# Head experts of a four-layer gated block: bias as rows of the first product, gate exponents placed ahead of the stack's eviction, new order tables

**Profile.** How to read it: one execution, slowest core, us unless ns; L and a number is a source line. 1 busy time by engine, 2 the same in 40 slices (tenths; PEclk the granted TensorE clock), 3 DMA queues, 4 the chain that set the end, 5 groups by cost and what they waited for, 6 DMA issues and landing times.

```text
span 269.4 us, 5282 instructions; the slowest of 8 cores (262.0 to 269.4 us)
## 1 busy us (share of the span) xinstructions
PE 222.8 (83%) x1938; PEld 161.1 (60%) x1938; DVE 181.4 (67%) x610; ACT 135.3 (50%) x287; POOL 91.3 (34%) x127
## 2 busy tenths in 40 slices
PE   2868986999999989978336899789988777997996
PEld 2645664999998745634115566578975553543444
DVE  5757957297547898789967587867856347457513
ACT  2348932664354648645135567632112025569972
POOL 4824675999924039703311000000001020113420
PEclk9999999799899999999756599999998557589999
DMA  6729940159930020000000000000000000000000
GB/s 159 224 71 310 290 170 0 51 178 351 333 101 7 1 80 0 2 0 5 0 0 0 0 2 4 0 0 2 0 2 0 1 0 0 2 0 4 1 2 19
DMA packets 5785, 16.00 MB, mean 59 GB/s; under 512 B 640, under 2 KB 3328, under 8 KB 5120
## 3 DMA queue, kind: packets, MB, share of 16 engines
q1 hardware_dynamic: 5760, 15.67, 18.5%
HBM read 14.35 MB, written 0.13 MB: 54 GB/s over the span
## 4 chain that ended last, share of the span: by engine, by line
PE 55%; DVE 17%; ACT 11%; DMA 5%; issue 4%; POOL 3%; SPq 3%; DVEq 0%; POOLq 0%; ACTq 0%
PE ps L695 6%; PE ps L709 5%; PE ps L609 5%; PE ps L777 5%; DMA pack_l<-in_l 4%; PE ps L849 4%; PE ps L575 4%; ACT rl L982 3%; PE ps L623 3%; DVE ps L1243 3%; PE ps L667 3%; SPq L1564 3%; PE ps L764 3%; PE ps L836 3%; PE ps L596 2%
## 5 line engine op out<-in xcount | busy, mean ns | idle before, releaser
L430 POOL TENSOR_TENSOR rstd<-vare,minus_half 128x1 f32<-128x1 f32 x20 | 11.4, 570 | 124.3 <-DVE vare L1209 115.5
L982 ACT ACTIVATE rl<-ps,nm 128x256 f32<-128x256 f32 x96 | 38.7, 476 | 16.4 <-DVE nm L1243 13.4
L609 PE MATMUL ps<-pack_first,rl 128*128 128x128 f32 x192 | 31.0, 290 | 8.0 <-ACT rl L982 7.2
L609 PEld LDWEIGHTS ps<-pack_first,rl 128*128 128x128 f32 x192 | 21.4, 144 | 17.8 <-ACT rl L982 14.5
L1243 DVE CUSTOM_DVE_ANT_0 ps<-ps,pack_mask 128x256 f32<-128x256 f32 x64 | 25.4, 450 | 2.8 <-PE ps L596 2.7
L1089 ACT ACTIVATE pT<-ps,pack_ffn 128x512 f32<-128x512 f32 x32 | 21.0, 692 | 6.8 <-PE ps L836 6.6
L1258 DVE COPY pT<-ps 128x512 f32<-128x512 f32 x24 | 16.5, 687 | 8.4 <-PE ps L609 8.4
L1025 ACT ACTIVATE pT<-ps,log_alpha 128x512 f32<-128x512 f32 x18 | 12.4, 691 | 17.7 <-PE ps L709 17.7
L709 PEld LDWEIGHTS ps<-xT,pack_l 128*128 128x128 f32 x144 | 20.5, 205 | 1.0
L1320 DVE SCALAR_TENSOR_TENSOR pT<-pT,rl 128x512 f32<-128x512 f32 x18 | 13.4, 759 | 10.4 <-ACT rl L1026 7.5
L709 PE MATMUL ps<-xT,pack_l 128*128 128x128 f32 x144 | 20.3, 287 | 0.0
(11 more groups left out here) (245 smaller groups left out, 450.3 us busy)
## 6 DMA issues: line engine op xcount, KB each, us to landing
pack_ffn<-in_ffn SPq DMA_DIRECT2D x1, 3140.0 KB, 19.3
pack_l<-in_l SPq DMA_DIRECT2D x3, 1024.0 KB, 10.6
pack_l<-in_l SPq DMA_DIRECT2D x3, 512.0 KB, 7.9
pack_lora<-in_lora SPq DMA_DIRECT2D x1, 1536.0 KB, 10.5
kS<-kp SPq DMA_DIRECT2D x36, 32.0 KB
pack_ffn<-in_ffn SPq DMA_DIRECT2D x1, 768.0 KB, 15.6
pack_att<-in_att SPq DMA_DIRECT2D x1, 641.0 KB, 14.9
pack_att<-in_att SPq DMA_DIRECT2D x1, 576.0 KB, 6.1
```

Of the source, the lines that this page charges most:

```text
L609: last = pe.transpose(bank(rot[n % 2], k * T, T), rl[h][:, n % 2, k * P:(k + 1) * P], W["ident"])
L982: ins = act.activation(rl[h][:, n % 2, k * S:(k + 1) * S], bank(rot[n % 2], k * S, S), ACT.Exp, bias=nm[h][:, g, j + k:j + k + 1], scale=- ...
```

**Starting point.**

- time, median of 3 runs: 268.76 us (268.18 to 270.28)
- profiled execution, its own time: 271.17 us
- its span, slowest core (5): 269.4 us (cores 262.0 to 269.4)
- granted TensorE clock, that core: 0.899 of full speed
- busy: PE, DVE, ACT, POOL: 83%, 67%, 50%, 34%

**Reference program.**

```python
def _L3_ffn_ref(x, Wm, bm, expert_emb, W1, b1, W2, b2, Wo, bo):
    H, E, K = (8, 16, 2)          # HD = 16, I = 64
    h = x @ Wm + bm
    t = h.reshape(bs * L_ * H, HD)
    logits = t @ expert_emb
    w = jax.nn.softmax(logits, axis=-1)
    topw, topi = jax.lax.top_k(w, K)
    hmid = jax.nn.gelu(jnp.einsum('td,edi->tei', t, W1) + b1, approximate=False)
    eo = jnp.einsum('tei,eio->teo', hmid, W2) + b2
    sel = jnp.take_along_axis(eo, topi[:, :, None], axis=1)
    comb = (sel * topw[:, :, None]).sum(axis=1)
    out = comb.reshape(bs, L_, d)
    return out @ Wo + bo
...
x = x + jnp.tanh(g_ffn[3]) * _L3_ffn_ref(_layernorm(x, axis=-1), ...)
```

**Change tried.** The bias `b1` leaves the Gelu. Three rows of `w1`, in a segment that was zero, hold it; `less` lets the program cut them into bf16 parts as it does the weights, and `bias_row` puts ones into the matching rows of the stack at both evictions. In the order of each half, VectorE makes logits, maxima and differences before it evicts the second bank of the stack, and ScalarE takes the exponents before it evicts the first. The tables of POOL, PE, ACT and DVE are new over their whole length (shown here in part).

```diff
-                  "f3_h", "f3_stack", "f3_exp", "f3_gT_0", ...
+                  "f3_h", "f3_exp", "f3_stack", "f3_gT_0", ...
@@ ORDER (POOL, PE, ACT, DVE: all rows differ) @@
     "ACT": (
-        "p3 a2 b2 a b p a b a2 b2 a3 b3 a4 b4 a4 b5 p a b2 p a2 b p b a2 b2 a4 b2 a11 b8 a3 b3 a4 p a b3 a2 b a2 b "
...
-        "a3 b a2 b a b2 a b a9 b a b a6 b a4 b3 a b2 a2 b5 a4 b8 a2 b2 a2 b6 a b2 a b5 "
+        "p3 a2 b2 a b a b a2 b2 a3 b3 a4 b4 a p b a b a b a b2 p a b a b p a b2 a3 b a b a2 b p b a6 b a2 b a2 b a "
...
+        "b a b2 a b3 a b2 a2 b3 a b a2 b3 a2 b3 a b2 a3 b a2 b a b2 a2 b a9 b2 a5 b4 a2 b a b a5 b5 a2 b a2 b4 a b "
+        "a b2 a2 b7 a b3 a b5 "
@@ ScalarE, head_experts @@
                     act.activation(qf[h][:], bank(b0, 0, T), ACT.Identity, bias=W["l3_bm"]).then_inc(...)
-                    yield from stacked(3)
                     yield
                     act.wait_ge(*part_of(h, "f3_lgm"))
                     act.activation(gates[h][:].rearrange("p h e -> p (h e)"), oh[h][:, 0, :], ACT.Exp)\
                        .then_inc(sem(f"layer_act_{h}"), 1)
+                    yield
+                    act.wait_ge(*of(h, "stack_ps", 2 * 3 + 1))
+                    act.activation(qS[h][:, 0:4, :].rearrange("p j t -> p (j t)"), bank(b0), ACT.Identity, bias=W["bias_row"])\
+                       .then_inc(sem(f"layer_act_{h}"), 1)
...
-                        act.activation(hid3[h][:, k % NPB, :], bank((b0, b1)[k % 2]), ACT.Gelu,
-                                       bias=W["l3_b1"][:, k % NEP:k % NEP + 1]).then_inc(sem(f"e_act_{h}"), 1)
+                        act.activation(hid3[h][:, k % NPB, :], bank((b0, b1)[k % 2]), ACT.Gelu)\
+                           .then_inc(sem(f"e_act_{h}"), 1)
@@ VectorE @@
-                def stacked(n):
+                def parts_of_q():
                     yield from split(step, dve, qp[h][:], qf[h][:], qrest[h][:])
                     dve.engine_nop().then_inc(sem(f"q_parts_{h}"), 1)
+
+                def second_stack(n):
                     yield
                     dve.wait_ge(*of(h, "stack_ps", 2 * n + 2))
-                    dve.tensor_copy(qS[h][:, 4:8, :].rearrange("p j t -> p (j t)"), bank(b1)).then_inc(sem(f"stacked_{h}"), 1)
+                    to = qS[h][:, 4:8, :].rearrange("p j t -> p (j t)")
+                    if n < 3:
+                        ins = dve.tensor_copy(to, bank(b1))
+                    else:
+                        ins = dve.tensor_scalar(to, bank(b1), W["bias_row"], None, ALU.add)
+                    ins.then_inc(sem(f"stacked_{h}"), 1)
@@ VectorE, attention @@
-                    yield from stacked(a)
+                    yield from parts_of_q()
+                    yield from second_stack(a)
@@ VectorE, head_experts @@
-                    yield from stacked(3)
+                    yield from parts_of_q()
                     lg, g, m = y[h][:].rearrange("p (r e) -> p r e", e=E3), gates[h], mx8[h]
                     yield
                     dve.wait_ge(*part_of(h, "f3_lg"))
...
                     dve.tensor_tensor(oh[h][:, 0, :].rearrange("p (r e) -> p r e", e=E3), lg,
                                       m[:, :, 0:1].to_broadcast([P, H3, E3]), ALU.subtract).then_inc(sem(f"layer_dve_{h}"), 1)
+                    yield from second_stack(3)
                     for r in range(H3):
                         ins = dve.max_index(ix8[h][:, r, :], m[:, r, :], lg[:, r, :])
@@ layout @@
+    w1[1, -1, 0:NPART] = I["L3_ffn_b1"].reshape(E3 * I3)
+    less[1, -1, 1, 0:1] = less[1, -1, 2, 0:2] = -1.0
     w1[:, 0:NSEG] = I["L3_ffn_W1"].transpose(1, 0, 2).reshape(HP, 1, DH, E3 * I3)
...
-    o["l3_b1"] = I["L3_ffn_b1"].reshape(NEP, P).T
+    o["bias_row"] = np.zeros((P, 1), f)
+    o["bias_row"][P - DH:P - DH + NPART] = 1.0
```

More of the change, by code:

```diff
@@ L95 @@
                   *attention_steps(2)[1], "l3_q", "l3_exp", "l3_pT",
-                  "f3_h", "f3_stack", "f3_exp", "f3_gT_0", "f3_gT_1", "f3_gT_2", "f3_gT_3"),
+                  "f3_h", "f3_exp", "f3_stack", "f3_gT_0", "f3_gT_1", "f3_gT_2", "f3_gT_3"),
     "layer_dve": ("f1_qx", "f1_y", "f1_qh", "l3_max", "l3_p", "l3_head", "f3_lgm", "f3_gate"),
@@ L112 @@
     "POOL": (
-        "p a b a p b p49 b p a p23 a2 p a p b3 p7 a3 p a b3 a b a b2 a b a3 b a b2 a4 b3 a2 b4 "
+        "p a b a b p49 b p a p24 a2 p a p2 b p b p b p4 a2 p a2 b3 a2 b3 a b a3 b2 a b3 a2 b a2 b a2 b3 "
     ),
     "PE": (
[5 rows of a table removed]
[6 rows of a table added]
     ),
     "ACT": (
[3 rows of a table removed]
[4 rows of a table added]
     ),
     "DVE": (
[5 rows of a table removed]
[7 rows of a table added]
     ),
@@ L1614 @@
     "l3_wi": (P, DK3), "l3_wo": (P, 8, P), "l3_wm": (P, P), "l3_bm": (P, 1), "l3_emb": (P, P), "l3_w1": (P, E3 * I3),
-    "less": (P, 2), "l3_b1": (P, NEP), "l3_w2": (P, NEP, 32), "l3_fo": (P, 2, P),
+    "less": (P, 2), "bias_row": (P, 1), "l3_w2": (P, NEP, 32), "l3_fo": (P, 2, P),
 }
@@ L1630 @@
     "ffn2": ("l2_w1", "l2_w3", "l2_w2", "l2_wg", "l2_bias2"),
-    "ffn3": ("l3_wm", "l3_bm", "l3_emb", "less", "l3_b1", "l3_w2", "l3_fo"),
+    "ffn3": ("l3_wm", "l3_bm", "l3_emb", "less", "bias_row", "l3_w2", "l3_fo"),
     "l3_w1": ("l3_w1",),
```

**Effect.** The edit saved 2.6% of the run time.

| | before | after |
|---|---|---|
| time, median of 4 runs | 269.52 us (268.18 to 270.73) | 262.05 us (261.1 to 263.77) |
| ratio | | 0.9742, interval 0.9695 to 0.979 |
| profiled execution, own time | 271.17 us | 262.42 us |
| spans of the cores | 262.0 to 269.4 us | 256.3 to 260.6 us |
| busy PE, DVE, ACT (slowest core) | 222.8, 181.4, 135.3 us | 213.2, 178.0, 131.8 us |

The account below looks back on a forecast made before the run. After x of the third attention, a relay between engines in each half, then TensorE, was taken to set the time. Sum: 268.8 - 2.9 - 0.5 - 0.5 + 0.5 = 265.4 us, range 261.8 to 269.3.

Parts of the forecast that it names:

- I take 2.9 us off half a's chain: Half a, stack eviction to first Gelu: maxima, exponents and most of the table load fit under stack products, saving 2.9 us.
- I count about 0.5 us here: Half b's same steps: both 1.28 us table loads stay but start sooner, while TensorE builds b's stack; about 0.5 us saved.
- The clock term: TensorE's tail, at granted clock 0.50 in 228 to 236 us: filled earlier, it may regain the clock earlier; about 0.5 us.
- The biases cost nothing: Bias rows in the stack's product: rows of a product that runs anyway, evictions and Gelus of the same size; no cost.
- The collisions: Head experts of both halves: what the two halves take from each other, 0.5 us added to the time.
- The rival for a slower end: New tables put a TensorE gap into a dense stretch, clock falls to 0.50, 271 us; slower by over 1%: 0.09.

**Why the direction of the forecast held, and which terms did not.**

The forecast was 265.4 us, 3.4 us less than the 268.8 us it started from; measured were 262.05 us against 269.52 us, 7.5 us less. The direction held for the reason given: the gates' work left the chain behind the stack. The size came out at twice the forecast.

**The main cause.** The kernel went from 269.5 to 262.05 us because in each half of the head experts the logits, maxima, differences and exponents now run ahead of the evictions that wait for the stack, for the most part while TensorE still builds it, and because the order tables of VectorE, ScalarE and TensorE are made for that. The tables gave nothing without the steps. With the old order of steps and everything else of the change kept, the kernel took 269.81 us (ratio 1.0025, 0.9987 to 1.0064). The new tables with the old steps and without the bias rows gave 269.52 us (0.9992). The new steps under the old tables throughout were not run. So the gain belongs to the pair, and how it divides is open. Of the step order VectorE's part counts: with ScalarE's part alone undone the kernel took 262.86 us. The tables of the stages ahead can be the old ones (263.06 us).

**"I take 2.9 us off half a's chain" was mis-sized.** On core 0, where half a's last norm began at 214.38 us before and 214.47 us after, its first Gelu came only 1.4 us earlier. The eviction, the maxima and the exponents did leave the chain, but the 1.28 us table load, most of which was to lie under the stack products, lies behind them. In ScalarE's queue a copy for half b (L1074) stands ahead of the load; it waits for a transpose that TensorE makes behind the stack, so the load began at 222.48 us, 0.9 us after the stack's end at 221.61. The stack itself ended at 221.59 us before and 221.61 us after.

**"I count about 0.5 us here" for half b was the larger miss, the other way.** Half b's first Gelu came 5.2 us earlier on that core (240.95 to 235.76), of which 1.5 us are its last norm's earlier start (229.44 to 227.92). Before, its logits were copied at 236.36 us, after the eviction at 235.75; its differences came at 238.43, behind two steps of half a, and in ScalarE's queue two Gelus of half a stood between b's eviction and its exponents at 239.32. After, the differences stand at 232.58 and the exponents at 233.56. Both table loads are still there, in the same engine time; what changed is that half b's Gelus can start right behind them, and half a's two Gelus come later. The core's end came 4.4 us earlier: that is the gain on a core whose clock did not fall again, before or after.

**The clock term was too small.** The forecast put 0.5 us on an earlier return of the clock. In the one profiled execution before, three of eight cores took 50.5 us from half b's norm ahead of its last attention to the end, and five took 47.9 us; in the one after, all eight took 43.3 to 43.5 us. On the three, the granted clock fell a second time: core 5 was at 0.74 and 0.50 in 225 to 235 us, after a TensorE gap (1.1 us busy of 2.5, from 224.3 to 226.8 us). The gap alone does not bring the fall, as core 0 of the same execution had the same gap (1.1 of 2.5 us, from 222.7 to 225.2 us) and stayed at 1.00. What differed was how late the clock had come back from the fall ahead of it: in the 2.5 us before the gap it was 0.56 to 0.58 on the three cores and 0.75 to 0.81 on the five. With the bias rows alone, which leave the gap as it is, it was 0.54 to 0.70 there on seven cores, and all seven fell again; on the one at 0.80 it stayed up. After the change it came back just as late on all eight cores (0.50 to 0.57), but TensorE is busy 1.7 to 1.9 us of the 2.5 us that were the gap, and none fell. A kernel with the new head experts behind the old tables, whose slowest core had 15 us at 0.50 to 0.53, was back at 1.00 from 225 us on too. That the filled gap is what keeps the clock up is the likeliest reading; no run closed the gap by itself at the same order.

The difference between the two kinds of core, 50.5 - 47.9 = 2.6 us, is what such a second fall costs here, and since the metric is the slowest core it counts in full. So the measured 7.5 us are roughly 4.4 us of shorter stretch and 2.6 us of a fall that no longer comes. In the two profiled executions the spans differ by more, 269.4 to 260.6 us; there the slowest core also came into the stretch 1.7 us earlier (216.8 to 215.1 us), which no run assigns to the change.

**"The biases cost nothing" was wrong in an unexpected direction.** They save engine time: a 512-column Gelu with its bias in a tile took 692 ns and without 603 ns, 2.9 us of ScalarE over 32 Gelus, against 0.3 us for the four evictions that now add the row. By the Trainium skill ("ScalarE: Activation LUTs", What ACT_TABLE_LOAD costs) each per-partition pointer operand adds about 93 ns to an activation; the 89 ns here agree. Little of it reaches the end: with the bias rows alone the kernel before took 268.29 us (0.9907 to 0.9982), and putting the bias back into the changed kernel made the stretch 1.0 us longer and moved the time by 0.6 us, inside the interval.

**The collisions.** The 0.5 us added for what the two halves take from each other were not seen as such. The rival for a slower end (a gap from the new tables lowers the clock) named a gap that exists: with the new tables and the old steps TensorE was busy 2.23 of 5 us from 220 to 225 us on the slowest core, at half clock through 230 us. But its stretch of 51.6 us was hardly longer than the 51.3 us of a core whose clock came back in between, so there it is the waiting and not the clock that costs. With the new steps the gap is gone. In sum, the terms for the two halves less the collisions came to 2.9 us in the forecast, and the end came 4.4 us earlier; the clock's term was 0.5 us, and it brought 2.6 us. That 262.05 us still lay in the range, whose lower end was 261.8 us, owes something to luck: the 1.5 us too much for half a offset part of what was missing for half b.

**What to carry to other kernels.**

In an in-order queue, an instruction that waits for a long producer belongs behind everything that could run meanwhile, for the other half too. Here 1.3 us of ready work of VectorE (logits, maxima, differences) was put ahead of a 0.75 us eviction in each half, with the matching swap on ScalarE and tables made for it, and the whole gave 7.5 us, 2.6 us of them by a fall of the clock that no longer comes. Price such a move for every place where it recurs, not only the first on the chain, and look at the clock of all cores, since the slowest one sets the time. An interleaving table and the order of steps it interleaves are one thing: changing the table alone gave nothing, and taking the steps back under the new table cost 7.8 us, part of it a misfit that the kernel before did not have.

**What was not expected of the hardware.**

- An activation of 128x512 from PSUM took 692 ns with a bias tile and 603 ns without, and with the bias row ScalarE's eviction of the stack took 670 to 689 ns instead of 580 to 599. VectorE's took 751 ns as an addition of a column against 691 ns as a cast.
- A switch of ScalarE's tables showed as 1.28 us and no more: before, the Gelu ended at 242.34 us, the load ran from 242.35 to 243.63 and the exponents began at 243.65.
- Two cores of one execution, with one program and the same TensorE gap of 1.1 us busy in 2.5, differed by 2.6 us in the same stretch: one stayed at a granted clock of 1.00 behind the gap, and one, whose clock had come back later, was at 0.50 from 230 to 235 us.
